# The rows of the final gather are computed after the first routed tile is prepared, not within the shared expert's stage

### What does this kernel compute?

```python
TOP_K = 4
logits = jnp.einsum('ed,btd->bte', gate_w, x)
scores = jax.nn.sigmoid(logits) + gate_b
weights, indices = jax.lax.top_k(scores, TOP_K)
weights = weights / weights.sum(-1, keepdims=True)
shared_out = jax.nn.silu(x @ w1_shared) * (x @ w3_shared) @ w2_shared
one_hot = jax.nn.one_hot(indices, n_experts, dtype=x.dtype)
router_probs = (weights[..., None] * one_hot).sum(-2)
h1 = jnp.einsum('btd,edc->btec', x, w1_routed)
h2 = jnp.einsum('btd,edc->btec', x, w3_routed)
h3 = jax.nn.silu(h1 * h2)
experts_out = jnp.einsum('btec,ecd->bted', h3, w2_routed)
routed_out = jnp.einsum('bted,bte->btd', experts_out, router_probs)
return shared_out + routed_out
```

### What does the change do?

`output_rows()` is taken out of the shared stage, where it stood between `sh_low(13)` and `shared_added(12)`. The same four instructions are written out behind `low_rows(0, 0)`, ahead of the first `tile_step`, whose first work on VectorE is `low_rows(1, 1)`. Operands, sizes and the semaphore are unchanged.

```diff
@@ -1947,16 +1947,6 @@
-            def output_rows():
-                choices = onehot_all[:, :].rearrange("p (j e) -> p j e", e=NE)
-                link(v.tensor_tensor(
-                    choices, choices,
-                    row_base[:, :].unsqueeze(1).to_broadcast([P, TT * TOPK, NE]), ALU.mult))
-                link(v.tensor_reduce(out_row_f[:, :], choices, AX.X, ALU.add))
-                link(v.tensor_tensor(out_row_f[:, :], row_all[:, :], out_row_f[:, :],
-                                     ALU.subtract))
-                v.tensor_copy(out_row[:, :], out_row_f[:, :]).then_inc(s["out_rows_known"], 1)
-
@@ -2193,7 +2183,6 @@
             more_tables()
             sh_product(14)
             sh_low(13)
-            output_rows()
             shared_added(12)
             sh_low(14)
             sh_product(15)
@@ -2243,6 +2232,14 @@
             low_rows(0, 0)
 
 
+            choices = onehot_all[:, :].rearrange("p (j e) -> p j e", e=NE)
+            link(v.tensor_tensor(
+                choices, choices,
+                row_base[:, :].unsqueeze(1).to_broadcast([P, TT * TOPK, NE]), ALU.mult))
+            link(v.tensor_reduce(out_row_f[:, :], choices, AX.X, ALU.add))
+            link(v.tensor_tensor(out_row_f[:, :], row_all[:, :], out_row_f[:, :], ALU.subtract))
+            v.tensor_copy(out_row[:, :], out_row_f[:, :]).then_inc(s["out_rows_known"], 1)
+
             for t in range(3):
                 tile_step(t, t % 2)
```

### Where does the old version spend its time?

How to read it: one execution, slowest core, us unless ns; L and a number is a source line. 1 busy time by engine, 2 the same in 40 slices (tenths; PEclk the granted TensorE clock), 3 DMA queues, 4 the chain that set the end, 5 groups by cost and what they waited for, 6 DMA issues and landing times.

```text
span 835.4 us, 17118 instructions
## 1 busy us (share of the span) xinstructions
PE 776.0 (93%) x4685; PEld 697.9 (84%) x4694; DVE 435.3 (52%) x940; ACT 298.6 (36%) x583; POOL 499.7 (60%) x360
## 2 busy tenths in 40 slices
PE   4778899979899799999999999999999999999994
PEld 4765687867787699999999999999999999999993
DVE  5989686987878534333333333433333333334334
ACT  1557447457431132333222333233322233333320
POOL 1332758673765595620886752585883497888470
PEclk9898999999999999999999999999999999999998
DMA  8476249992243455342555435264555257999897
GB/s 302 131 277 251 72 161 316 405 366 78 70 173 148 156 182 181 93 164 78 182 190 180 155 117 178 87 200 149 181 189 183 77 193 140 226 223 218 178 220 283
DMA packets 68348, 153.56 MB, mean 184 GB/s; under 512 B 6721, under 2 KB 8769, under 8 KB 68321
## 3 DMA queue, kind: packets, MB, share of 16 engines
q0 software_dynamic: 23888, 70.86, 31.1%
q1 hardware_dynamic: 43280, 80.26, 28.1%
q10 hardware_dynamic: 1152, 2.10, 0.7%
HBM read 85.43 MB, written 67.76 MB: 183 GB/s over the span
## 4 chain that ended last, share of the span: by engine, by line
PE 77%; DVE 11%; ACT 4%; POOL 3%; issue 2%; DMA 2%; SPq 0%; DVEq 0%; ACTq 0%; POOLq 0%
PE bank L753 39%; PE bank L770 21%; PE bank L1219 4%; PE bank L761 3%; POOL dispatched L602 3%; PE bank L794 2%; PE bank L908 2%; PE bank L885 2%; PE bank L778 1%; PE bank L935 1%; DVE amax L1719 1%; DMA wa<-in_fside_BxS2xS_dram 1%; DVE row_max L1766 1%; DVE xa L1763 1%; ACT wa L1327 1%
## 5 line engine op out<-in xcount | busy, mean ns | idle before, releaser
L753 PE MATMUL bank<-ring,xr_hi 128*128 x1264 | 262.0, 329 | 1.6 <-DVE xr_lo L2214 1.6
L753 PEld LDWEIGHTS bank<-ring,xr_hi 128*128 128x128 f32 x1264 | 210.3, 188 | 8.5 <-issue 1.8
L770 PE MATMUL bank<-ring,ht_hi 112*128 (+1 forms) x570 | 181.0, 399 | 2.9 <-DVE acc L1819 1.5
L753 PE MATMUL bank<-ring,xr_lo 128*128 x632 | 152.5, 322 | 0.0
L542 POOL CAST ring<-raw 128x1408 fp32r<-128x1408 f32 x34 | 46.3, 1360 | 144.7 <-PE bank L753 121.0
L1275 ACT ACTIVATE ht_hi<-bank 128x384 fp32r<-128x384 f32 x95 | 46.6, 491 | 235.3 <-PE bank L761 230.9
L770 PEld LDWEIGHTS bank<-ring,ht_hi 112*128 112x128 f32 x570 | 104.4, 189 | 21.6 <-issue 4.0
L2223 DVE TENSOR_TENSOR ht_lo<-bank,ht_hi 128x384 fp32r<-128x384 f32 x79 | 44.0, 558 | 146.5 <-ACT ht_hi L1275 146.4
L2239 DVE TENSOR_SCALAR y_out<-bank,tile_weight 128x512 f32<-128x512 f32 x79 | 59.4, 752 | 102.6 <-PE bank L770 102.6
L770 PE MATMUL bank<-ring,ht_lo 112*128 (+3 forms) x285 | 112.7, 395 | 0.0
L544 POOL TENSOR_TENSOR ring<-raw,ring 128x1408 fp32r<-128x1408 f32 x34 | 109.5, 3219 | 2.8
(11 more groups left out here) (240 smaller groups left out, 1098.9 us busy)
## 6 DMA issues: line engine op xcount, KB each, us to landing
raw<-in_L_ffn_w_routed_dram POOLq DMA_DIRECT2D x32, 704.0 KB, 5.5
x_in<-dispatched SPq DMA_DIRECT2D x79, 264.0 KB, 2.7
expert_out<-zero_rows SPq DMA_DIRECT2D x9, 2304.0 KB, 16.0
expert_out<-y_out SPq DMA_DIRECT2D x79, 256.0 KB, 2.0
raw<-in_L_ffn_w_routed_dram POOLq DMA_DIRECT2D x16, 448.0 KB, 4.4
dispatched<-zero_rows SPq DMA_DIRECT2D x1, 4224.0 KB, 20.4
acc<-in_x_dram SPq DMA_DIRECT2D x4, 1024.0 KB, 11.3
raw<-in_L_ffn_w_routed_dram POOLq DMA_DIRECT2D x16, 256.0 KB, 4.3
```

The costliest lines, as they stand in the source:

```text
L753: last = mm(outs[m], half[:, c * P:(c + 1) * P], ring13(w, slot_at, c, m), start=(c == 0 and half is x_hi and w == HI13), stop=(c == KC - ...
L770: last = mm(into[:, :], half[0:size, c * P:(c + 1) * P], ring2(w, slot_at, c), start=(n == 0), stop=(n == 8))
```

### How long did it take before?

| what | value |
|---|---|
| median of 3 runs | 837.05 us (836.46 to 839.0) |
| profiled execution, its time | 837.05 us |
| its span | 835.4 us |
| PE / DVE / POOL busy | 776.0 / 435.3 / 499.7 us |
| the four instructions on DVE | 275.13 to 278.08 us |
| TensorE's wait for the first routed tile's load | 0.74 us, to 289.12 |
| TensorE busy from 300 to 340 us | 40.00 of 40.00 us, granted clock 1.00 |

### What was predicted before the run?

TensorE was taken to bound the routed stage; with the scatter's gain of up to 0.68 us counted, the second tile's start moved from 295.75 to about 297.2, +1.5 us, giving 838.6 us, range 836.2 to 842.0.

### Did it help?

New time over old: 1.0073, so slower.

The changed kernel takes 842.43 us (median of 6 runs, 841.52 to 844.03), and the kernel before, run beside it, 836.5 us (835.74 to 839.0). The ratio is 1.0073, with an interval of 1.0056 to 1.009: slower by about 0.7%. The profiled execution took 844.45 us, a little more than any of the six, with a span of 842.8 us against 835.4; so the traces lie 7.4 us apart and the medians 5.9.

A forecast was written before the change was run, and what follows sets the result against it.

The forecast's parts named there:

- odds that leaned to no change: Whole kernel: faster by over 0.3% 0.04, within 0.3% 0.54, slower by over 0.3% 0.42.
- where it would hurt: First routed tiles: product waits for GpSimd's fill until about 293.3, runs to 294.5, reduction to 295.7.
- four small instructions of the kernel before: Products of two SBUF operands beside a GpSimd fill: four tiny ones took 4.66 us, ending just behind it.
- the forecast's likeliest case: Second routed tile on TensorE starts at about 297.2, not 295.75: +1.5 us, 838.6 us.
- the conversion was priced as free of waits: Behind the reduction, ending at 295.7: difference and conversion both done by about 296.2, without a wait.
- the small difference would miss the gap between two fills: It then waits for the next fill, to about 299, and the second tile begins near 300.4: +4.6 us.
- The forecast's other case: Small difference waits for a second fill, with TensorE's clock kept: +4.6 us, 841.6 us, slower by 0.5%.
- TensorE's clock was taken as kept: In the second-wait case of 841.6 us, TensorE keeps its clock through the delay before the second routed tile.
- The forecast's slowest case: The second wait before the second routed tile, TensorE's clock kept: 841.6 us, slower by 0.5%.
- the gain: End of the shared stage: the scatter beside the product, 1.65 us against its neighbours' 0.97, gives up to 0.68 us.

The follow-up runs named there:

- the first comparison: The changed kernel against the kernel before, run beside it: 842.43 us against 836.5, ratio 1.0073 (1.0056 to 1.009).
- the second: The changed kernel run again, unmodified, beside the version with 40 TensorE transposes: 841.9 us, ratio to the kernel before 1.0055 (1.0041 to 1.0069).

### Why was the prediction wrong: the conversion waited too?

The forecast was 838.6 us as the likeliest time, with a range up to 842.0 and odds that leaned to no change. The changed kernel took 842.43 us, ratio 1.0073 (1.0056 to 1.009).

**The main cause.** The four instructions that compute the gather's rows were moved beside GpSimd's weight fills, and two of them were each held until the fill beside them ended: the 128x1024 product, which reads two tiles in SBUF, took 3.83 us, not 1.20, and the 128x64 conversion, from SBUF to SBUF, 3.02, not 0.20. The second routed tile's low half came so late that TensorE stood still for 4.41 us, in a stage where it is the bound. With the fill held back until they were done, the same instructions at the same place took 1.22 and 0.20 us, and the kernel 837.55 us against 837.69 of the kernel before. With the fill untouched and the product's small factor and the intermediate rows in PSUM, the product took 1.22 us and the conversion 0.22 beside it, and the kernel 837.0 us.

**Right: where it would hurt.** The forecast had the product run into the fill and wait for its end, then the reduction at its own length. The product ended 1.08 us behind the fill, and the reduction took 1.22. The forecast read this from four small instructions of the kernel before that together took 4.66 us and ended just behind a fill; the first 1.24 us of them lay ahead of that fill, beside GpSimd's conversion, which doesn't change the conclusion. With the conversion freed alone (the intermediate rows in PSUM) TensorE waited 2.17 us ahead of the second tile, about the 2.1 us that the forecast's likeliest case has there, and the kernel took 838.29 us against 837.69, ratio 1.0007 (0.9997 to 1.0018). So the likeliest case, 1.5 us slower, is that of another kernel, and the times of that one show 0.6 us, which the noise doesn't separate from nothing.

**Wrong: the conversion was priced as free of waits.** The forecast feared that the small difference would miss the gap between two fills, and let the conversion behind it pass. The opposite came out: the difference began at 297.07 as the fill began at 297.08 and took 0.22 us, and the conversion, from SBUF to SBUF, was held to the end of this fill. The trace of before had one reassuring row and one warning. A copy of one element per partition took 0.14 to 0.15 us all 79 times, 19 of them begun inside a fill. But an instruction with a single input, from SBUF to SBUF and of two elements per partition, was held to the end of a fill at 97.06:

```profile
93.83 3.23 POOL L544 TENSOR_TENSOR ring<-raw,ring 128x1408 fp32r<-128x1408 f32 x1
...
95.95 1.13 DVE L1743 TENSOR_SCALAR smooth<-ratio 128x2 f32<-128x2 f32 x1
...
97.20 0.15 DVE L1743 TENSOR_SCALAR smooth<-ratio 128x4 f32<-128x4 f32 x1
```

The same line on a tile twice as wide took 0.15 us once the fill was over. So a short one-input instruction could be seen to wait, and the forecast did not use it.

The forecast's other case, 4.6 us slower at 841.6 us, had the wait end with the second fill but held the difference there, not the conversion. That it lies only 0.8 us from the measured time is partly luck. In the traces the second tile came 4.57 us late, counted from the first tile's transposes, less 0.57 us gained ahead of them: 4.0 us, so its wait was 0.6 us too long, while it gave nothing to the clock.

The Trainium skill bears on this in "SBUF — State Buffer", section "Who interferes with whom". It says that VectorE's second port pair is GpSimd's only one, that an instruction with two SBUF inputs contends with a GpSimd instruction that reads SBUF, and that copies and conversions can enter a two-port mode which contends as well, the later one waiting for the whole of the earlier. These traces agree: 3.02 us for the conversion from SBUF, 0.22 from PSUM beside the same kind of fill; 3.83 us for the product with two SBUF inputs, 1.22 with one. The reduction, with one input, was not held in any of them: with the small operands in PSUM it took 1.23 us wholly inside a fill's tensor-tensor.

**Wrong: TensorE's clock was taken as kept.** The forecast's slowest case, 841.6 us, kept TensorE's clock, and its range ended at 842.0. TensorE idled from 297 to 301 us, the granted clock of the next five microseconds was 0.55, and the second tile's first four products took 1.53 us instead of 0.81. In the traces this is worth 2.0 to 2.3 us: with TensorE doing transposes in its wait, the clock stayed at 1.00 and the second tile had reached its second half 2.73 us behind its start, not 5.03. By time alone it isn't shown: 841.2 us with the transposes and 841.9 without, side by side, with overlapping intervals. In "TensorE: Matmul & The Clock Gate", section "What's actually happening", the Trainium skill names two states, 1.2 GHz for an idle engine and 2.4 GHz for a busy one; the two levels here agree.

**Right, and small: the gain.** Without the product beside it, a scatter took 0.97 us instead of 1.65, and the wait for the first tile's load fell from 0.74 to 0.17 us; it was at most 0.21 us in every trace with the four instructions moved. The forecast gave up to 0.68 us, and this wait shows 0.57. With the waits removed by PSUM the kernel was 0.7 us faster than the kernel before (837.0 against 837.69, ratio 0.9987, 0.9977 to 0.9996), which fits. It is too small to set against the loss.

**The sum.** 4.41 us of wait and some 2.2 us of clock, less 0.57, are about 6.0 us; the first comparison measured 5.9 (842.43 less 836.5), the second 5.1 (841.9 less 836.76). The second does not close: its own trace lost 7.4 us from the first tile's transposes on, or 6.9 less the gain. Whether the clock fell in every execution or only in some can't be told from two profiles, and stays open.

### What carries over to other kernels?

Before work is moved into another engine's idle time, price it beside what runs there, not by its length alone: for VectorE look for GpSimd instructions in that stretch, and count every product of two SBUF tiles, and every conversion from SBUF to SBUF, as ending no sooner than the fill it meets, however small it is (here 64 elements per partition, and in another place 2; only the copy of 1 was free). A small operand or result put in PSUM takes the instruction out of that contest; here it cost one copy of 0.17 us. And where the engine that sets the pace is made to wait for some microseconds, add what its clock loses to the wait.

### What did the runs show of the hardware that was not expected?

- A conversion of 64 elements per partition, 0.20 us alone, waited 3.02 us for a GpSimd tensor-tensor from SBUF, and 0.22 us was enough with its source in PSUM. In the kernel before, a one-input instruction of two elements per partition took 1.13 us inside such a fill and ended 0.02 us behind it, while 19 of 19 copies of one element per partition begun inside one took 0.14 to 0.15 us.
- The instruction that was held doesn't run its full length after the release: the product of 1.20 us ended 1.08 us behind the fill, and the conversion of 0.20 us ended 0.05 us behind its own.
- GpSimd waits as well: its conversion of 1.36 us took 2.11 when it began while the held product still ran, in each of the five traces where this happened.
- A wait of 4.4 us was enough for the granted clock to fall to 0.55 in the next five microseconds; one of 2.17 us left it at 1.00.
